# Cross attention of layers 1 to 3: the division by the softmax sum moves from two VectorE operations to sixteen ScalarE copies

**Profile.** How to read it: one execution, slowest core, us unless ns; L and a number is a source line. 1 busy time by engine, 2 the same in 40 slices (tenths; PEclk the granted TensorE clock), 3 DMA queues, 4 the chain that set the end, 5 groups by cost and what they waited for, 6 DMA issues and landing times. The chain is left out here.

```text
span 5478.5 us, 110304 instructions
## 1 busy us (share of the span) xinstructions
PE 4705.0 (86%) x43448; PEld 3266.8 (60%) x43448; DVE 3166.7 (58%) x6640; ACT 2488.8 (45%) x5391; POOL 2329.8 (43%) x2354
## 2 busy tenths in 40 slices
PE   5788888795999997789979999659979999977898
PEld 3466666683566666655556666435546666667565
DVE  4667766345666664444456666646556666654444
ACT  2565655321566652254435556322225666511554
POOL 1466766300566660033326666323316666600332
PEclk8899999866999996699989999779989999966899
DMA  1433333001433330011033443111113334200110
GB/s 51 155 98 115 102 113 95 16 0 38 109 102 96 97 84 8 19 46 46 31 83 99 116 109 98 29 46 37 47 46 101 96 98 115 64 14 2 54 46 31
DMA packets 238296, 376.95 MB, mean 69 GB/s; under 512 B 87696, under 2 KB 154616, under 8 KB 237626
## 3 DMA queue, kind: packets, MB, share of 16 engines
q1 hardware_dynamic: 237888, 371.31, 23.8%
HBM read 208.73 MB, written 28.54 MB: 43 GB/s over the span
## 5 line engine op out<-in xcount | busy, mean ns | idle before, releaser
L1853 DVE TENSOR_REDUCE cross_top_parts<-cross_score_ps 128x1 f32<-128x512 f32 (+3 forms) x1536 | 844.5, 570 | 513.3 <-PE cross_score_ps L1577 510.9
L1553 POOL TENSOR_TENSOR cross_probs_low<-cross_probs 128x512 f16<-128x512 f32 (+1 forms) x768 | 657.5, 881 | 955.4 <-ACT cross_probs L1779 955.0
L1553 POOL TENSOR_TENSOR cross_probs_low<-x_norm_t 128x512 f16<-128x512 f32 (+1 forms) x768 | 659.1, 880 | 338.4 <-ACT x_norm_t L1779 338.0
L2215 PE MATMUL ffn_up_ps<-ffn_xnt_high,ffn_w_up_high 128*128 128x512 f16 x992 | 390.2, 393 | 150.1 <-POOL ffn_w_up_low L2172 83.9
L2318 DVE TENSOR_TENSOR ffn_hid_low<-ffn_hid_piece,ffn_hid_high 128x512 f16<-128x512 f32 (+1 forms) x384 | 384.9, 1009 | 198.8 <-ACT ffn_hid_piece L2270 99.4
L1592 PE MATMUL cross_weight_ps<-cross_q_parts,cross_k_rows 98*128 98x128 f16 (+3 forms) x4992 | 469.4, 225 | 34.0 <-issue 13.6
L1577 PE MATMUL cross_score_ps<-cross_k_rows,cross_q_parts 33*128 33x512 f16 (+3 forms) x1280 | 436.5, 347 | 30.7 <-DVE cross_top_parts L1853 16.3
L1592 PEld LDWEIGHTS cross_weight_ps<-cross_q_parts,cross_k_rows 98*128 98x128 f16 (+3 forms) x4992 | 343.9, 101 | 176.7 <-issue 107.7
L2233 PE MATMUL ffn_out_ps<-ffn_w_down_high,ffn_hid_high 128*128 128x256 f16 (+1 forms) x1536 | 419.7, 273 | 8.2 <-DVE ffn_hid_low L2318 8.2
L2233 PE MATMUL ffn_out_ps<-ffn_w_down_low,ffn_hid_high 128*128 128x256 f16 (+1 forms) x1536 | 418.4, 272 | 0.0
L2233 PE MATMUL ffn_out_ps<-ffn_w_down_high,ffn_hid_low 128*128 128x256 f16 (+1 forms) x1536 | 418.4, 272 | 0.0
(11 more groups left out here) (307 smaller groups left out, 11007.0 us busy)
## 6 DMA issues: line engine op xcount, KB each, us to landing
cross_k_rows<-cross_k_high SPq DMA_DIRECT2D x768, 100.1 KB, 2.2
cross_k_rows<-cross_k_low SPq DMA_DIRECT2D x384, 100.1 KB, 2.2
cross_ctx_high<-kept_ctx_high SPq DMA_DIRECT2D x45, 800.5 KB
cross_ctx_low<-kept_ctx_low SPq DMA_DIRECT2D x45, 800.5 KB
x_res<-in_ctx SPq DMA_DIRECT2D x48, 512.0 KB, 5.3
cross_ctx<-in_ctx_t SPq DMA_DIRECT2D x15, 1601.0 KB, 7.6
kept_ctx_high<-cross_ctx_high SPq DMA_DIRECT2D x16, 800.5 KB, 10.2
kept_ctx_low<-cross_ctx_low SPq DMA_DIRECT2D x16, 800.5 KB, 11.5
```

The source lines that it names most:

```text
L1553: pool.tensor_tensor(probs_low[u % 2][0:m, t0:t0 + k, :], probs[u % 2][0:m, t0:t0 + k, :], upper_half(m, u % 2, t0, t0 + k), ALU.subtract) ...
L1853: dve.tensor_reduce(top_parts[:, u % 2, n:n + 1], score_ps[n % 2][:, 0:w], AX.X, ALU.max).then_inc(part_found, 1)
L2215: mm = pe.matmul(bank[0:w, :], wp[:, c, part * hidden + a:part * hidden + a + w], xp[:, c, h * BANK:(h + 1) * BANK], start=(c == 0 and j = ...
```

**Old kernel.**

- median of 3 runs: 5487.01 us (5479.67 to 5492.6)
- profiled execution: 5480.31 us, its span 5478.5 us
- TensorE busy over the span: 4705.0 us (86%)
- VectorE busy: 3166.7 us (58%)
- ScalarE busy: 2488.8 us (45%)
- GpSimd busy: 2329.8 us (43%)

**Computes.**

```python
# B = 16 batches, S = 64 queries, width 256, 16 heads of 16; 1601 keys; float32
def _L1_xattn_ref(query, key, value, mask, Wq, bq, Wk, bk, Wv, bv, Wo, bo):
    ...
    q = _split_heads(query @ Wq.T + bq)
    k = _split_heads(key @ Wk.T + bk)
    v = _split_heads(value @ Wv.T + bv)
    scores = jnp.einsum('bhqd,bhkd->bhqk', q, k) / jnp.sqrt(jnp.float32(D_K))
    m = mask[:, None, :, :] != 0
    scores = jnp.where(m, scores, NEG_INF)
    p_attn = jax.nn.softmax(scores, axis=-1)
    p_attn = jnp.where(m, p_attn, 0.0)
    x = jnp.einsum('bhqk,bhkd->bhqd', p_attn, v)
    x = x.transpose(0, 2, 1, 3).reshape(B, S, D_MODEL)
    return x @ Wo.T + bo
...
    x = x + _L0_xattn_ref(...)
    x = x + _L0_attn_ref(...)
    x = x + _L0_ffn_ref(...)
    x = x + _L1_xattn_ref(_layernorm(x, axis=-1), ctx_1024, ctx_1024, mask_Bx1xS2_ik0, ...)
    x = x + _L1_attn_ref(...)
    x = x + _L1_ffn_ref(...)
    x = x + _L2_xattn_ref(_layernorm(x, axis=-1), ctx_1024, ctx_1024, ...)
    x = x + _L2_attn_ref(...)
    x = x + _L2_ffn_ref(...)
    x = x + _L3_xattn_ref(_layernorm(x, axis=-1), ctx_1024, ctx_1024, mask_Bx1x1xS2_ik0, ...)
    x = x + _L3_attn_ref(...)
    x = x + _L3_ffn_ref(...)
    return x
```

**Patch.** VectorE keeps only the reciprocal of the eight sums, now in unit 0 of the next batch, and waits there for the sixteen copies of the batch before it. ScalarE makes `mixed` in sixteen copies with a per-partition scale, one for each unit and half of the partitions, 64 partitions by 32 elements: eight in unit 0 and eight in unit 1, each time between the copy of the maxima (masked layers) or the last exponentials (layer 2) and the copy of the unit's raw result. The semaphore `mixed_out` counts sixteen a batch. Values and their order of arithmetic are otherwise as before.

```diff
--- before.py
+++ after.py
@@ -1706,7 +1706,7 @@
                             weights(*after(b, u, q, 1), 0)
                             weights(*after(b, u, q, 1), 1)
                         if u == 2 and not paired:
-                            pe.wait_ge(mixed_out, 2 * (b + 1))
+                            pe.wait_ge(mixed_out, 2 * UNITS * (b + 1))
                             turn_result()
                         if ahead_3:
                             scores(*after(b, u, q, 3), 0)
@@ -1742,7 +1742,7 @@
                             scores(*after(b, u, q, 3), 3)
 
                 pipeline(body)
-                pe.wait_ge(mixed_out, 2 * (B + 1))
+                pe.wait_ge(mixed_out, 2 * UNITS * (B + 1))
                 turn_result()
 
             @block.scalar
@@ -1790,6 +1790,18 @@
                     act.wait_ge(mixed_done, UNITS * b + u + 2)
                     act.activation(raw[q][:, u, :, :], mixed_ps[:, 0:2 * (dv + 1)].rearrange(
                         "p (n f) -> p n f", n=2), ACT.Copy).then_inc(raw_done, 1)
+
+                def share_out(n, u, q):
+
+                    if u == 0:
+                        act.wait_ge(share_done, n + 1)
+                        if n:
+                            act.wait_ge(mixed_turned, n)
+                    for h2 in range(2):
+                        rows = slice(S * h2, S * h2 + S)
+                        f = DH * h2
+                        act.activation(mixed[rows, :, u, :], raw[q][rows, u, :, f:f + dm], ACT.Copy,
+                                       scale=share[rows, u:u + 1]).then_inc(mixed_out, 1)
 
                 if split:
                     for n in range(NCP):
@@ -1835,6 +1847,9 @@
                             exps(*after(b, u, q, 1)[:2], 3)
                         if not paired and ahead_2:
                             put_top(*after(b, u, q, 2))
+                        if u < 2:
+                            for u2 in range(u * UNITS // 2, (u + 1) * UNITS // 2):
+                                share_out(b, u2, 1 - q)
                         keep_raw(b, u, q)
                         do_fill(2 * u + 1)
                         if prepare and split:
@@ -1844,6 +1859,8 @@
                                 context_high(n, b + 2, q)
 
                 pipeline(body)
+                for u in range(UNITS):
+                    share_out(B, u, 1)
 
             @block.vector
             def _(dve):
@@ -1874,17 +1891,12 @@
                             "p (t u f) -> p t u f", u=UNITS, f=dv), v_parts[q][0:m, t0:t0 + k, :, 0, 0:dv],
                             ALU.subtract).then_inc(v_split, 1)
 
-                def share_out(n, q):
+                def share_of(n, q):
 
                     dve.wait_ge(raw_done, UNITS * n + 1)
+                    if n:
+                        dve.wait_ge(mixed_out, 2 * UNITS * n)
                     dve.reciprocal(share[:, :], raw[q][:, :, 0, dv]).then_inc(share_done, 1)
-                    dve.wait_ge(share_done, n + 1)
-                    for h2 in range(2):
-                        rows = slice(S * h2, S * h2 + S)
-                        f = DH * h2
-                        dve.tensor_tensor(mixed[rows, :, :, :].rearrange("p n u f -> p u n f"), raw[q][rows, :, :, f:f + dm],
-                                          share[rows, :].unsqueeze(2).unsqueeze(3).broadcast_to([S, UNITS, 2, dm]),
-                                          ALU.mult).then_inc(mixed_out, 1)
 
                 def put_result(n):
 
@@ -1973,8 +1985,8 @@
                                 find_top(*following, 1)
                         if u:
                             do_low(2 * u - 1)
-                        if u == 1:
-                            share_out(b, 1 - q)
+                        if u == 0:
+                            share_of(b, 1 - q)
                         if not paired and u == 2:
                             put_result(b)
                         if ahead_3 and not paired:
@@ -1986,7 +1998,7 @@
                             join_top(*following)
 
                 pipeline(body)
-                share_out(B, 1)
+                share_of(B, 1)
                 put_result(B)
                 dve.wait_ge(heads_out, B + 1)
                 if zero_if_masked:
```

**Predicted.** TensorE was taken as the limit of the fused part of layers 1 to 3, so only its waits count. The terms, 26 - 6 - 10 + 3 = 13 us slower, gave 5500 us, range 5474 to 5522.

**Outcome.** The kernel now needs 3.4% more time.

The changed kernel takes 5671.4 us (median of 4 runs, 5667.13 to 5676.84) against 5487.19 us before; the ratio is 1.0337, 95% interval 1.0319 to 1.0355. It is 184 us slower, where 13 us slower was forecast.

What follows compares the result with a forecast made beforehand.

Steps and rivals of the forecast that it cites:

- What bounds the kernel: Fused part of layers 1 to 3: TensorE is the limit, busy 196.99 of 200 us; only its waits change the end.
- The gain from VectorE: Multiplications leave VectorE, so TensorE's waits for a maximum go: 0.24 us a batch in masked layers, about 0.6 in layer 2.
- a few long waits: Masked layers: the few long TensorE waits for a maximum should go, about 6 us less.
- The size of the row: Eight ScalarE copies in each of two units: some 0.3 us each, costing 0.2 as neighbours overlap, 1.7 us for eight.
- In the first unit ScalarE's idle gaps take that up: First of the two units: ScalarE's idle time absorbs the 1.7 us of eight copies.
- a gain of 7: Layer 2 transposes later: keeps 16 times 0.6 or about 10 us, gives perhaps 3 back by a fuller ScalarE.
- The wait of the transpose: Masked layers, second unit: the transpose waits 0.8 us for the last eight copies; over 32 batches 26 us.
- The way to a faster kernel that I named: Small copies every 0.12 us or so end with the transpose's old start; only VectorE waits go: 5465 us, chance 0.23.

Runs made afterwards that it cites:

- 0.96 us (5474.6): Changed kernel with eight copies of all 128 partitions, four a unit, in place of sixteen of 64, second head left out: 5474.62 us.
- 1.81 us (5559.4): Changed kernel with its sixteen copies each of all 128 partitions, the first of each pair into an unread tile, second head left out: 5559.4 us.

**Why the prediction was wrong.**

The forecast was 5500 us (5474 to 5522); the kernel takes 5671.4 us against 5487.19 before, 171 us more than forecast.

The main cause, stated outright: in each of the first two units of a batch ScalarE makes eight small copies in a row, and the row takes 2.73 us, where 1.7 was forecast. The copies stand ahead of the copy of the unit's raw result, which the next product of TensorE waits for (81.0 us in all), and the masked layers' transpose waits for the last of them (80.8 us, the ends of layers included). Net of the waits that they replaced, TensorE's idle time grew by 114.8 us. In most batches its clock then halves (13 times from 1404 to 2060 us), and over the kernel its 43448 products are busy 75.5 us longer. With the copies left out the kernel took 5459.2 us; with the raw copy ahead of them and the masked layers' transpose later, 5528.2 us.

- **What bounds the kernel: right.** In the stretch of layer 1 that was read, TensorE was busy 196.99 of 200 us before, and the new waits of TensorE came out in the time: 161.8 us of them, 184 us of time.
- **The gain from VectorE: right in the sum, wrong in its parts.** I took 0.24 us a batch in the masked layers (8 us, swallowed by the new wait in my sum), 6 us for a few long waits and 10 us in layer 2, 24 in all; without the copies the kernel gained 22 us. That the sums agree is in part luck, since the share of layer 2 did not show: between the ends of layer 1's attention and layer 2's convolution the profiled run without copies took 1495.5 us, before 1492.0. The masked layers gave the gain. In layer 2 the waits for a maximum, 11.6 us before, nearly went (2.0 left), but waits of the weight products that the profile ascribes to nothing ("issue") rose from 13.6 to 27.6 us; why is open.
- **The size of the row: the step that failed first.** I took 0.3 us a copy, right (0.318), and 0.2 from start to start, because neighbours overlap by 0.1; the two neighbours that I read this from both use all 128 partitions. In a row of scaled copies of the same partitions it is so: full copies started 0.217 us apart. The change makes them in turn on partitions 0 to 63 and 64 to 127, and then each starts after the end of the last, 0.344 us apart. With the same copies ordered by half the kernel took 5568.5 us, 103 us less. The Trainium skill, "ScalarE: Activation LUTs", section "What ACT_TABLE_LOAD costs", states about 280 ns plus 0.833 ns an element for an operation with one per-partition operand, and an overlap of about 93 ns between neighbours; by that a copy should cost about 214 ns, an estimate. Full copies agree (308 ns long, 217 apart), copies that change halves do not (318 long, 344 apart).
  The trace of before held a hint of it. In layer 0, pairs of ScalarE copies that read the two halves of one bank in turn (and write the same 64 partitions) show no overlap, 1.21 us for two of 0.59, where four full copies of 0.39 us took 1.27. Timeline of the kernel before:

```profile
155.69 1.21 ACT L1070 ACTIVATE cross_q_parts<-cross_score_ps 64x512 f16<-64x512 f32 x2 [3.15 <-PE cross_score_ps L909]
...
576.33 1.27 ACT L1062 ACTIVATE x_norm<-cross_raw,cross_share 128x128 f32<-128x128 f32 x4
```

- **"In the first unit ScalarE's idle gaps take that up": wrong.** The gaps lie before the fill and the exponentials, and the row stands behind them, ahead of the raw copy. What counts is the slack of that one copy, the time by which it may be late before TensorE stands, and the trace of before shows it. The raw copy of unit 0 and the next product that needs it, in the timeline of the kernel before:

```profile
1612.01 0.23 ACT L1791 ACTIVATE cross_raw<-cross_mixed_ps 128x66 f32<-128x66 f32 x1
...
1614.10 0.57 PE L1602 MATMUL cross_mixed_ps<-cross_v_parts,x_norm_t 128*128 128x66 f16 x13
```

  From the copy's end at 1612.24 to 1614.10 there are 1.9 us. 2.73 us overrun that by about 0.9, and 0.97 was measured. In layer 2 such a wait struck twice a batch, 1.5 us each; the layer became 45 us longer, where I had a gain of 7.
- **The wait of the transpose: mechanism right, size wrong.** 0.8 us a batch was forecast, 1.99 was measured, just about what the longer row makes of the same sum: with the row put where the raw copy began, 1617.65 + 2.73 is 1620.4 against the transpose's 1618.59, 1.8 us.
- **What a wait does to TensorE's clock: left out.** In layer 1 it fell from 1.00 to 0.50 (2.4 to 1.2 GHz) in a wait of 1.99 us and stayed low for some 7 us; over the kernel the slower products are 75.5 us, for which the sum had nothing. The Trainium skill, "TensorE: Matmul & The Clock Gate", section "What's actually happening", puts the gate's setting down to how busy the array has been recently; the trace agrees for this wait, in which the array was busy 0.03 of 2 us, and other falls came without such a wait (below).
- **The ends of the layers: left out.** There the sixteen copies take 5.48 us with nothing beside them, where two VectorE operations took 0.87: 14 us in three layers.

The size of the row alone does not save the forecast. A row of 1.7 us lies between the runs with 0.96 us (5474.6) and 1.81 us (5559.4); on the line between them it gives about 5548 us, an estimate. So about 120 of the 171 us are the lost overlap with all that follows from it, the clock included; the other 50 are what the sum put at nothing even for a row of 1.7 us: the clock, the raw copy and the ends of the layers.

The way to a faster kernel that I named, copies every 0.12 us, was never near: the shortest start to start of these scaled copies was 0.21 us.

**What to carry to other kernels.**

Work put into the idle time of an engine must be charged against the slack of the operation that it is placed ahead of, not against the idle share: ScalarE was busy 61% of the stretch of layer 1 that was read (121.11 of 200 us), and two rows of 2.73 us a batch in the wrong place cost 212 us over 48 batches. Where one row of small operations gates two consumers, moving one consumer can show nothing (here 0 us for the transpose and 33 for the raw copy, 143 for both), so move both before the theory is dropped. Small copies with a per-partition scale were best at full width here; where they must be half width, do all of one half first (1.93 us for eight in place of 2.73).

**What was unexpected of the hardware.**

- In a row of small scaled ScalarE copies neighbours overlap by about 0.1 us if they use the same partitions (start to start 0.217 us full, 0.21 us in one half) and not at all if they change between 0 to 63 and 64 to 127 (0.344 us). It is no rule for every pair of neighbours: a raw copy behind four full copies started 0.02 us after their end (1616.58 against 1615.60 + 0.96), and with the raw copy ahead, a row of the change, whose first copy is on partitions 0 to 63, started 0.10 us before the full-width raw copy ended:

```profile
1633.20 0.23 ACT L1791 ACTIVATE cross_raw<-cross_mixed_ps 128x66 f32<-128x66 f32 x1
1633.33 2.72 ACT L1803 ACTIVATE cross_mixed<-cross_raw,cross_share 64x32 f32<-64x32 f32 x8
```

  What makes two neighbours overlap is therefore open.
- Moving the masked layers' transpose behind the unit's last fill turned its 2 us wait into one for the raw copy and left the time alone (5672.3 against 5671.4 us). Putting the raw copy ahead of the eight copies took away a wait of about 1 us in unit 0 and gave layer 1 nothing, its mean clock going from 0.95 to 0.93.
- The clock can fall without a wait to match. With both moves made, TensorE was busy all of the 2 us ahead of the fall and 1.90 of those in which it fell:

```profile
1620.00:1622.00 2.00, 2.00 (x32) 1.41 (x31) 1.84 (x3) 1.93 (x7) 2.00 (x3) 1.00 0.12 25
1622.00:1624.00 2.00, 1.90 (x19) 1.07 (x18) 1.09 (x4) 1.85 (x7) 0.82 (x2) 0.64 0.18 40
1624.00:1626.00 2.00, 2.00 (x8) 0.90 (x7) 0.29 (x1) 1.56 (x5) 0.89 (x1) 0.50 0.83 258
```

  From 1404 to 1700 us it fell so in four batches, and TensorE was busy at least 1.85 us of each 2 us around these falls. Why is open; the kernel before kept 1.00 throughout the stretch of 40 us with the same units:

```profile
1600.00:1640.00 40.00, 39.33 (x449) 25.47 (x447) 27.05 (x56) 24.34 (x60) 26.10 (x31) 1.00 0.40 108
```

  It is part of what both moves did not bring back.
